# A four-layer decoder on one core: routing and group norm rebuilt, feed-forward matrices loaded in the norm's block

## The diff under test

The group norm of L0_attn is one pipeline: W_v is centred per head beforehand, so that no mean is subtracted, the variance is taken per group of four batches, the gate is kept turned (features on partitions), and weight, bias and gate are applied behind the transpose. The product with out_proj in L1_attn reads its input without a copy and runs with three buffers. The router's logits are computed per batch in the norm block, tokens on partitions. A norm that keeps its result writes it once. The second biases of the routed layers are added to a tile's result, and no longer to X. The routing weights are computed in the block of the tiles. The first two matrices and the first two gathers of the tiles are issued in the block that lists the rows. The plain feed-forward layers issue their first matrices in the block of a norm in front of them.

```diff
 layer_norm:
+                def turn(b, u):
+                    pe.wait_ge(*ndone.at(b + 1))
+                    pe.wait_ge(*nev.at(b - 3))
+                    for c in range(2):
...
+                if direct or per_batch is not None:
+                    lag = 2
+                    for b in range(B + lag):
+                        if b < B:
+                            turn(b, b % 4)
+                        if per_batch is not None and b >= lag:
+                            if b == lag:
+                                pe.wait_ge(*k["pack_in"].at(32))
+                            pe.wait_ge(*nev.at(b - lag + 1))
+                            per_batch(pe, b - lag)
...
+                        if direct:
+                            v.tensor_scalar(keep[:, b * D:(b + 1) * D], xin, mv[:, 2 * b:2 * b + 1],
+                                            scale[:, b:b + 1], ALU.subtract, ALU.mult).then_inc(ndone.sem, 1)
+                            continue
...
+def expert_slots(k, ctx, name, dram, layout, experts):
+    slots = [k.tile(ctx, f"{name}_w{e}", [KP, layout["_total"]], F32) for e in range(min(experts, 2))]
+    def load_first(sp):
+        for e, slot in enumerate(slots):
+            sp.dma_start(slot[:, :], dram[e, :, :]).then_inc(k[f"exp_in{e}"].sem, 16)
+    return slots, load_first
...
+def logits_of(k, E, w):
+    def logits(pe, b):
+        for c in range(2):
+            last = pe.matmul(k.ps[0:T, 6, b * E:(b + 1) * E], k.XT[:, c, b * T:(b + 1) * T], w[:, c, :], start=(c == 0),
+                             stop=(c == 1))
+        return last
+    return logits
...
 list_rows (split from add_second_biases, whose products and additions it no longer holds):
+            @block.sync
+            def _(sp):
+                ahead["weights"](sp)
+            @block.gpsimd
+            def _(g):
+                g.wait_ge(*s["rg_rows"].at(1))
+                ahead["rows"](g)
...
 place_tokens:
-                for n in range(PICKS):
-                    ch.link(v.tensor_tensor(hit[:, :, :], slot[:, :, :],
-                                            pick[:, n:n + 1, :].broadcast_to([T, E, B]), ALU.is_equal))
-                    ch.link(v.tensor_tensor(hit[:, :, :], hit[:, :, :], g3, ALU.mult))
-                    ch.link(v.tensor_reduce(route.weight[:, n, :], by_token(hit), AX.X, ALU.add))
...
 expert_tiles (the removed lines above now stand at the start of VectorE's part):
-                for n in range(PICKS):
-                    for b in range(B):
-                        act.activation(shares[:, n, b, :], k.ident[0:T, 0:T], ACT.Copy,
-                                       scale=route.weight[:, n, b:b + 1])
+                    act.activation(shares[:, bass.ds(t, 1), :].rearrange("p n t -> p (n t)"), k.ident[0:T, 0:T],
+                                   ACT.Copy, scale=route.weight[:, bass.ds(t, 1)])
...
-                    v.tensor_copy(y[:, u, :], k.ps[:, 6 + u, 0:D]).then_inc(s["rg_y"].sem, 1)
+                    v.tensor_tensor(y[:, u, :], k.ps[:, 6 + u, 0:D], b2[:, bass.ds(e * D, D)], ALU.add).then_inc(
+                        s["rg_y"].sem, 1)
...
 project_out (L1_attn):
+                def turn(b):
+                    pe.wait_ge(*copied.at(b - 2))
+                    for c in range(2):
+                        last = pe.transpose(k.ps[:, b % 3, c * T:(c + 1) * T], of[:, b, c * KP:(c + 1) * KP],
+                                            k.ident[0:T, 0:T])
+                    last.then_inc(turned.sem, 1)
...
+                skewed([(0, turn), (2, product)])
...
 gate_out (L0_attn, in place of the group norm over all batches and of project_out), VectorE:
+                def spread(g):
+                    v.wait_ge(*squared.at(g + 1))
+                    ch.link(v.tensor_reduce(var[:, g, :], heads(sq[:, g % 2, :]), AX.X, ALU.add))
+                    v.tensor_scalar(var[:, g, :], var[:, g, :], 1.0 / HV, LN_EPS, ALU.mult, ALU.add).then_inc(
+                        vard.sem, 1)
+                def norm(g):
+                    v.wait_ge(*roots.at(g + 1))
+                    v.tensor_tensor(heads(of(g)), heads(of(g)), rstd[:, g, :].unsqueeze(2).broadcast_to([T, GH, HV]),
+                                    ALU.mult).then_inc(normed.sem, 1)
...
+                def by_gate(b):
+                    v.wait_ge(*lifted.at(b + 1))
+                    v.wait_ge(*silued.at(b // GB + 1))
+                    v.wait_ge(*done.at(b - 2))
+                    v.tensor_tensor(oT[:, b % 3, :, :], lift[:, b % 3, :, :], gate[:, :, b * T:(b + 1) * T],
+                                    ALU.mult).then_inc(gated.sem, 1)
...
+                spread(0)
+                spread(1)
+                norm(0)
+                skewed([(0, next_group), (0, by_gate), (2, add), (3, look)])
...
 gate_out, ScalarE:
+                def rise(b):
+                    act.wait_ge(*turned.at(b + 1))
+                    act.wait_ge(*gated.at(b - 2))
+                    for c in range(2):
+                        last = act.activation(lift[:, b % 3, c, :], k.ps[:, b % 3, c * T:(c + 1) * T], ACT.Identity,
+                                              bias=p("gn_b")[:, c:c + 1], scale=p("gn_w")[:, c:c + 1])
+                    last.then_inc(lifted.sem, 1)
...
 sub_l0_attn, VectorE:
+                ch.link(v.tensor_reduce(means[:, :], heads, AX.X, ALU.add))
+                ch.link(v.tensor_scalar(means[:, :], means[:, :], 4.0 / D, None, ALU.mult))
+                v.tensor_tensor(heads, heads, means[:, :].unsqueeze(2).broadcast_to([KP, 8, D // 4]),
+                                ALU.subtract).then_inc(centred.sem, 1)
...
 sub_ffn, sub_l1_attn, sub_l2_attn:
+    layer_norm(k, pack=(tile, dram, lay["_total"]), ahead=load_first, per_batch=E and logits_of(k, E, chunks(p("router"), 2)))
...
+    layer_norm(k, rms_w=p("post_w"), source=YR, plain=False, ahead=load_first, meanwhile=add_to_stream)
...
+    layer_norm(k, pack=(tile, dram, lay["_total"]), keep=U, ahead=load_first)
```

More of the change, by code:

```diff
@@ L272, in _ @@
             def _(pe):
[L273 to L280, removed]
+                def turn(b, u):
+                    pe.wait_ge(*ndone.at(b + 1))
+                    pe.wait_ge(*nev.at(b - 3))
+                    for c in range(2):
+                        rows = slice(c * KP, (c + 1) * KP)
+                        of = chunks(keep[:, :], B)[:, b, rows] if direct else xn[:, u, rows]
+                        last = pe.transpose(k.ps[0:KP, u, c * T:(c + 1) * T], of, k.ident[0:T, 0:T])
+                    last.then_inc(ntr.sem, 1)
+                if direct or per_batch is not None:
[8 more added lines that the diff above has]
+                            per_batch(pe, b - lag)
+                else:
+                    with pe.Fori(0, B // 4) as i:
+                        for u in range(4):
+                            turn(4 * i + u, u)
             @block.scalar
@@ L348, in _ @@
             def _(sp):
[L349 to L353, removed]
+                if pairs > 1:
+                    with sp.Fori(1, pairs) as ei:
                         for ep in range(2):
@@ L443, in feed_forward, with router @@
                   down_added=n * GB, exp_in0=16 * ((experts + 1) // 2), exp_in1=16 * (experts // 2))
-def router(k, E, w, bias, gates, mode):
+def logits_of(k, E, w):
[5 more added lines that the diff above has]
+    return logits
+def router(k, E, bias, gates, mode):
     nc = k.nc
@@ L462, in router @@
         inv = sb("rt_inv", [T, B])
-        mm, ev, tr, lgd = k["rt_mm"], k["rt_ev"], k["rt_tr"], k["rt_lg"]
         gv, ga = k["gate_v"], k["gate_a"]
-        n_g = 1 if mode == "topk_sum" else E
         g3 = gates[:, :].rearrange("p (e b) -> p b e", b=B)
         with nc.Block(no_gpsimd_drain=True) as block:
[L468 to L487, removed]
             @block.scalar
             def _(act):
[L491 to L497, removed]
+                k.table(act, ACT.Exp)
                 act.wait_ge(*gv.at(1))
@@ L503, in _ @@
                 ch = Chain(v, k["vec_step"])
[L504 to L509, removed]
+                of = chunks(k.ps[0:T, 6, 0:B * E], B)
+                if bias is None:
+                    v.tensor_copy(lg[:, :, :], of)
+                else:
+                    v.tensor_tensor(lg[:, :, :], of, bias.unsqueeze(1).broadcast_to([T, B, E]), ALU.add)
                 ch.link(v.memset(ahead[:, :, :], 0.0))
@@ L629, in own_rows, with list_rows, _ @@
-                def own_rows():
-                    for w in range(2):
-                        last = v.tensor_tensor(owned[:, :, w, :], past[:, :, 0:most - 1],
-                                               along(ids[:, w * picks:(w + 1) * picks], most - 1), ALU.mult)
-                    ch.link(last)
-                def places(c):
+        k.advance(gs_copied=1, gt_tr=B // 4, gt_ev=B // 4, gb_mm=B // 2, gb_added=B // 2)
+def list_rows(k, route, consts, ahead):
+    s = k.signals
+    picks, part = PICKS * B, PICKS * B // 4
```

(181 more changed lines are left out.)

326 lines of the change are left out of this document (110 added, 216 removed).

## The program it belongs to

```python
x = x + L0_attn(layernorm(x))      # RWKV: W_r, W_k, W_v, W_g, decay, group norm per head, gate, W_o
x = x + L0_xattn(layernorm(x), ctx_768)
x = x + L0_ffn(layernorm(x))       # one expert: (sum of top-2 softmax) * (gelu(x w1 + b1) w2 + b2)
x = x + L1_attn(layernorm(x))      # long convolution, out_proj, then a gated MLP of its own
x = x + L1_xattn(layernorm(x), ctx_768)
x = x + L1_ffn(layernorm(x))       # 8 experts, top 2, silu(a) * g
x = x + L2_attn(layernorm(x))      # linear attention, then an MLP (p1, gelu, p2)
x = x + L2_xattn(layernorm(x), ctx_768, mask)
x = x + L2_ffn(layernorm(x))       # 8 experts, top 2, gelu
x = x + L3_attn(layernorm(x))
x = x + L3_xattn(layernorm(x), ctx_768, ctx_768)
x = x + L3_ffn(layernorm(x))       # fixed gates, 4 experts, relu

# group norm in L0_attn, per token and head of 64 features, then the gate and W_o:
#   o = (o - mean) / sqrt(var + 1e-5) * gn_weight + gn_bias ;  out = (o * silu(g)) @ W_o.T
# a routed feed-forward, for a token n with its two experts e:
#   out[n] = sum_e weight[n, e] * (act(x[n] W1[e] + b1[e]) W2[e] + b2[e])
```

## Baseline

| | |
|---|---|
| time, median of 3 | 3351.38 us |
| the profiled execution | 3345.55 us, span 3343.8 us |
| busy PE, DVE, ACT, POOL | 84%, 45%, 39%, 27% |
| mean granted TensorE clock | 0.9 |
| a VectorE pass over 112x4096 (group norm) | 4.42 us |
| a residual addition, 112x256 from PSUM | 0.42 us |
| statistics of two batches | 0.74 us |
| granted clock from 290 to 333 us, and from 1680 to 1707 us | 0.70, 0.50 |

### One profiled run, no edit

The page is one execution under the profiler, slowest core; times in us unless marked ns, Lnnn a source line. Parts: engine busy times, 40 slices in busy tenths (PEclk is TensorE's granted clock), DMA queues, the critical chain, the costliest instruction groups (busy, mean ns, idle before and its releaser), DMA issues. The chain is left out here.

```text
span 3343.8 us, 57353 instructions
## 1 busy us (share of the span) xinstructions
PE 2799.0 (84%) x18661; PEld 1999.5 (60%) x18662; DVE 1519.8 (45%) x3568; ACT 1294.2 (39%) x3845; POOL 888.0 (27%) x570
## 2 busy tenths in 40 slices
PE   5653899969785989999689977899968998889799
PEld 2352566646454555555379844566637997776466
DVE  5676788840534133333532266665652001653211
ACT  1321677731442113333222221677733332772211
POOL 2351555510001022222113324454521221430000
PEclk8876999979898999999769977999976999898899
DMA  2000100000241010000236620100033555003000
GB/s 100 1 1 1 35 14 14 7 16 12 52 111 31 4 37 15 10 14 7 79 121 236 222 66 7 45 19 18 14 129 104 177 184 165 8 13 107 27 25 22
DMA packets 107205, 189.63 MB, mean 57 GB/s; under 512 B 56020, under 2 KB 81316, under 8 KB 95316
## 3 DMA queue, kind: packets, MB, share of 16 engines
q1 hardware_dynamic: 92834, 162.10, 15.3%
q0 software_dynamic: 6816, 18.62, 1.9%
q10 hardware_dynamic: 7442, 7.47, 0.8%
HBM read 169.46 MB, written 18.71 MB: 56 GB/s over the span
## 5 line engine op out<-in xcount | busy, mean ns | idle before, releaser
L1319 POOL TENSOR_TENSOR L_xattn_p<-L_xattn_p,L_xattn_ri 112x1500 f32<-112x1500 f32 (+1 forms) x192 | 435.8, 2270 | 640.3 <-DVE L_xattn_ri L1577 640.3
L1475 ACT ACTIVATE L_xattn_pT<-ps 125x448 f32<-125x448 f32 (+1 forms) x576 | 254.4, 476 | 371.0 <-PE ps L1393 370.7
L1487 ACT ACTIVATE L_xattn_p<-L_xattn_sa,L_xattn_ng 112x375 f32<-112x375 f32 x512 | 305.0, 598 | 70.4 <-DVE L_xattn_ng L1606 51.7
L1393 PEld LDWEIGHTS ps<-ident,L_xattn_p 112*125 112x125 f32 x1920 | 253.1, 190 | 115.4 <-ACT L_xattn_pT L1475 35.4
L1393 PE MATMUL ps<-ident,L_xattn_p 112*125 112x112 f32 x1920 | 294.7, 284 | 21.2 <-ACT L_xattn_pT L1475 11.3
L979 PEld LDWEIGHTS ps<-L_ffn_xsT,L_ffn_w 128*128 128x128 f32 x2240 | 265.5, 195 | 7.5 <-ACT L_ffn_xsT L1009 2.3
L979 PE MATMUL ps<-L_ffn_xsT,L_ffn_w 128*128 128x128 f32 x2240 | 266.5, 278 | 2.8 <-ACT L_ffn_xsT L1009 2.8
L267 POOL TENSOR_TENSOR ln_rstd<-ln_tmp,half 112x8 f32<-112x8 f32 x26 | 44.3, 1720 | 785.4 <-DVE ln_tmp L220 596.3
L1041 DVE COPY L_ffn_y<-ps 128x256 f32<-128x256 f32 x70 | 29.7, 424 | 374.9 <-PE ps L988 374.9
L988 PE MATMUL ps<-L_ffn_weights,L_ffn_hT 128*128 x840 | 192.9, 380 | 2.1 <-DVE L_ffn_hT L1052 2.1
L278 PE MATMUL ps<-ident,ln_xn 112*128 112x112 f32 x416 | 97.9, 395 | 108.8 <-DVE ln_xn L247 94.3
(11 more groups left out here) (403 smaller groups left out, 5266.5 us busy)
## 6 DMA issues: line engine op xcount, KB each, us to landing
L_ffn_w<-in_L_ffn_experts SPq DMA_DIRECT2D x74, 1024.0 KB, 5.1
L_attn_toeplitz<-L_attn_h SPq DMA_DIRECT2D x4, 3136.0 KB, 22.7
L_xattn_src<-in_ctx SPq DMA_DIRECT2D x32, 281.2 KB, 2.9
L_ffn_weights<-in_L_ffn_experts SPq DMA_DIRECT2D x8, 1028.0 KB, 15.0
L_xattn_src<-in_ctx SPq DMA_DIRECT2D x16, 375.0 KB, 3.0
L_xattn_keys<-in_ctx SPq DMA_DIRECT2D x16, 281.2 KB, 6.7
L_xattn_rows<-in_ctx_rows SPq DMA_DIRECT2D x16, 281.2 KB
L_ffn_weights<-in_L_ffn_experts SPq DMA_DIRECT2D x8, 516.0 KB, 8.5
```

The source lines that it names most:

```text
L1319: g.tensor_tensor(P[:, m % 4, :, :], P[:, m % 4, :, :], ri[:, m % 4, :].unsqueeze(2).broadcast_to([T, W, S2]), ALU.mult).then_inc(s["prob_ ...
L1393: last = pe.transpose(turned(t)[:, j * T:(j + 1) * T], P[:, m % 4, j, kc * KW:(kc + 1) * KW], k.ident[0:T, 0:T])
L1475: act.activation(PT[:, m % 4, kc, :, :].rearrange("p h t -> p (h t)"), turned(t), ACT.Copy).then_inc(s["pt_ev_a"].sem, 1)
L1487: last = act.activation(P[:, n % 4, j, :], at, ACT.Exp, bias=ng[:, n % 4, j:j + 1], scale=-1.0 if mask else 1.0, accum_out=rs[:, n % 4, j: ...
```

## On the chip

Change in run time: -3.6%.

The changed kernel takes 3228.35 us, the median of 4 runs (3221.62 to 3230.23); the kernel before took 3347.47 us in the same runs (median of 4). The ratio is 0.9639 with a 95% interval of 0.9613 to 0.9665: 119 us less. Forecast were 3225 us, between 3198 and 3258.

What follows compares the result with a forecast made beforehand. Blocks were taken as chains at whose ends all engines meet, so savings come off the end. Terms 36 + 10 + 48 + 2 + 27 + 4 = 127 us gave 3225 us, between 3198 and 3258; faster 0.95.

Steps and rivals of the forecast that it cites:

- group norm and output product of L0_attn: End of L0_attn, 80 us before: as a pipeline it should take 44 us, 36 saved.
- product with out_proj in L1_attn: L1_attn's product with out_proj, 33 us in the timeline, should need 23: 10 us saved.
- norm and logits, two routed layers: First normalised batch to router's first comparison, 22.8 us in L1_ffn, should take TensorE 16: 7 us saved per layer.
- weights out of the chain, list in one piece, two layers: Routed layers: weights leave the placing chain (2.3 us each); the list is ready 10.5 us earlier in each.
- list to first tile, two layers: Routed layers: first gather follows the list at once, without block change or matrix load beside it: 4.5 us each.
- logits of L0_ffn: L0_ffn's norm and router: computing the logits in the norm gives 2 us.
- waits for matrices, four layers: Plain feed-forward layers: waits go but for a block change, saving 8, 9 and about 5 each in two, 27 us.
- single write in L2_attn's norm: L2_attn's norm loses its second write: 4 us saved.
- The rival: Extra ScalarE copy and register load lengthen 70 tiles by 2 us each, half clock eats router's gain: 3378 us; slower 0.03.

## Afterwards

### Why the prediction was right, and which of its terms were off

The main cause of the 119 us is that chains with nothing beside them, at whose ends all engines wait, became shorter, and the largest part is the group norm of L0_attn with its output product: with the old one put back, L0_attn took 309.5 us instead of 269.1. Term by term, forecast and measured in the traces of before and after:

| | forecast | measured |
|---|---|---|
| group norm and output product of L0_attn | 36 | 41 (all of L0_attn) |
| product with out_proj in L1_attn, 32.8 to 18.6 us | 10 | 14 |
| norm and logits, two routed layers | 14 | 4.6 |
| weights out of the chain, list in one piece, two layers | 25.6 | 26 |
| list to first tile, two layers | 9 | 11 |
| logits of L0_ffn | 2 | -2.6 |
| waits for matrices, four layers | 27 | 23.5 |
| single write in L2_attn's norm, 14.7 to 9.9 us up to the next block's first product | 4 | 4.8 |
| sum | 127 | 122 |

The forecast's sum has each routed layer rounded to 24 us. Of the 122 us the spans show 119: stretches of unchanged code became longer and shorter by up to 4 us each, as the convolution in front of the product with out_proj (166.0 us instead of 162.0). That the total came within 3 us of the forecast is in part luck: the two output products were set 9 us too low, the logits 14 and the waits 3.5 too high. The list in one piece, the product with out_proj and the single write in L2_attn were not put back alone; their numbers are differences of two traces.

- **The pipeline at the end of L0_attn.** It was sized at 44 us where the old code took 80: 8 to the first normalised batches, 30 at about 1.75 us of VectorE per batch, 6 for the end. From the first instruction of its block (253.9 us) to the last statistics (291.0) it took 37: 8 to the first normalised group, as forecast, then 29 for the batches and the end together, with gate, addition and statistics of a batch behind one another in 0.96 us. In front of it L0_attn became 1.7 us longer.
- **The list and the first tile.** That 64 list instructions at about 0.22 us follow one another once the bias products are gone was right: 13.93 us, and from the first comparison to the finished list 43.4 us instead of 56.4 in both routed layers. With the first matrices and gathers issued in the tiles' own block again, list to first tile went from 4.2 and 3.4 us back to 9.3 and 9.7.
- **The logits, the step that failed.** The forecast gave TensorE about 1 us per batch in the norm, and it took 1.04. But it set the 16 us of these batches against 22.8 us from the first normalised batch to the router's first comparison, and left out what stands around them: 3.6 us until the first batches are turned and the router's matrix has landed, and 0.7 for the end of the block, 20.2 us in all. And it credited the gain to moving the logits. With the logits back in the router's block and the single write kept, norm to first comparison took 18.8, 18.1 and 18.0 us (L0_ffn, L1_ffn, L2_ffn), where it is 20.9, 23.1 and 22.2 with them in the norm, and was 18.3, 25.4 and 24.4 before. So the move lost 11 us in the three layers, and the rest of the change there won about 7 us in each routed layer: the single write let the transposes end 4.9 us sooner (5.5 us instead of 10.3 in L1_ffn), and the wide products of the router behind them met a clock of 1.00 instead of 0.50 to 0.60, which made the first eight of them 2.5 us shorter there and 1.6 in L2_ffn.
- **Why the move lost.** In the norm the logits are four instructions a batch with 112 weight columns and 8 moving columns each. TensorE did them with the transposes at a granted clock of 0.50 (1.2 GHz) from the first to the last, busy 5.00 us of 5.00. In the router's block the products with 448 moving columns ran at 1.00 (2.4 GHz), after transposes alone. Five wide products in front held 1.00 for the first batches, at 0.55 us a batch; then the clock fell in a stretch in which TensorE was busy 2.00 us of 2.00, and the rest took 1.04 us each. The Trainium skill, in "TensorE: Matmul & The Clock Gate", Part 1, calls the throttled state the default and says that activity releases it; here 5.00 us busy of 5.00 with these products did not release it, so not every activity did, and the measurement decides. By an estimate from these rows, 16 batches at 0.55 us instead of 1.04 would take 7.8 us less, more than the 2.1 to 5.0 us that the move lost in a layer: the half clock is enough to account for the loss. But no run held the clock up under these products to the end. With it up for part of the way the stretch fell to 18.6 to 20.4 us, against 18.0 to 18.8 with the logits in the router's block.
- **The waits for matrices.** Waits of 9.3, 9.8, 5.0 and 11.0 us in front of the first product became 1.6, 2.4, 1.4 and 6.2; the last contains an addition of 4.4 us that stands there anyway. That is 23.5 us for 27 forecast: a block change was taken as about 1 us and leaves 1.4 to 2.4. With the loads put back these four layers took 25 us more, the whole kernel 16.
- **The rival.** The strongest way to the other side had 3378 us, if the added ScalarE copy and the register loads lengthened each of the 70 tiles by 2 us and the half clock ate the router's gain. The second half came true for the most part, 4.6 us of 14 being left. The first did not: from the first turned tile to the end of L1_ffn it was 228.6 us before and 229.1 after, in L2_ffn 286.7 and 285.3.
- **What is left.** The cross-attention behind L0_attn, whose code did not change, took 372.2 us instead of 368.2, with the granted clock at 0.68, 0.50 and 0.54 in three stretches of 4 us where it had been 1.00. With the old group norm put back it took 368.2, and about 372 with the logits moved back or with the tiles' first loads issued late. With the matrices of the plain feed-forward layers loaded late it took 368.4, though the clock fell there too (0.66 and 0.50 over 8 us). What decides between the two lengths was not found.

### What to carry to other kernels

Where every stage ends with all engines waiting, add up the chain of each stage from its rows; terms that only take work out of such a chain can come true nearly in full, here 26 us measured for 25.6. Moving TensorE work into a gap is no gain by itself: look at how many instructions it becomes there and at the granted clock of the stretch, and count the fill and the end of the block. When two parts of a change act on the same stretch, undo one alone: the good total of a routed layer's norm hid one part that won 7 us and one that lost 5.

### What the runs showed of the hardware that was not expected

TensorE's clock can fall while the engine is busy without a gap: to 0.50 in the middle of the logit products, in both kernels that brought the clock to 1.00 as these products began, one with wide products in front and one with transposes alone. And stretches of unchanged code come in two lengths from one kernel to the next, 368 or 372 us for the cross-attention of L0, 96 to 97 or 99.6 us for that of L3. TensorE in the latter, 20 to 28 us behind its start, in stretches (length, busy time, granted clock, DMA share, GB/s) of the changed kernel and of the one with the old group norm:

```profile
2910.45:2914.45 4.00, 3.38 (x5) 0.50 0.07 23
2914.45:2918.45 4.00, 3.23 (x9) 0.91 0.00 0
```

```profile
2945.80:2949.80 4.00, 3.23 (x10) 1.00 0.03 9
2949.80:2953.80 4.00, 3.93 (x14) 1.00 0.27 74
```

The same work meets the half clock in one and not in the other. So a part worth 4 us is read from its own stretch of the trace; in the whole time it can drown: the 25 us of the matrices loaded late showed as 16.
